# A decoder layer with sixteen-head attention, a quantised product and 32 experts: the dense part rewritten as two halves side by side

**Trace summary.** The page is one execution under the profiler, slowest core; times in us unless marked ns, Lnnn a source line. Parts: engine busy times, 40 slices in busy tenths (PEclk is TensorE's granted clock), DMA queues, the critical chain, the costliest instruction groups (busy, mean ns, idle before and its releaser), DMA issues. The chain is left out here.

```text
span 1646.6 us, 29604 instructions
## 1 busy us (share of the span) xinstructions
PE 1193.6 (72%) x8392; PEld 673.7 (41%) x8393; DVE 855.4 (52%) x2452; ACT 550.5 (33%) x1042; POOL 911.4 (55%) x670
## 2 busy tenths in 40 slices
PE   0867376596756877568532029898989999999997
PEld 0433243343333343334322015454555555555554
DVE  3253466936669266692676145444544444444453
ACT  2224044050440504405052024343433434334443
POOL 0167435774357753587344626566565666566664
PEclk9989788798887978779755559999999999999999
DMA  8455415553174621755104667878887788877776
GB/s 253 103 198 193 147 39 135 173 191 131 39 160 163 206 100 39 135 192 192 58 1 58 123 190 154 206 177 188 222 190 185 182 216 176 210 131 142 142 138 93
DMA packets 159148, 245.78 MB, mean 149 GB/s; under 512 B 22208, under 2 KB 99200, under 8 KB 159024
## 3 DMA queue, kind: packets, MB, share of 16 engines
q1 hardware_dynamic: 113616, 152.11, 31.6%
q0 software_dynamic: 41104, 84.24, 26.4%
q10 hardware_dynamic: 4352, 8.45, 1.9%
HBM read 142.54 MB, written 90.24 MB: 141 GB/s over the span
## 5 line engine op out<-in xcount | busy, mean ns | idle before, releaser
L1179 POOL DMA_INDIRECT out<-y,idx_s x160 | 254.2, 1588 | 207.6 <-issue 86.9
L1439 PE MATMUL ps<-wbuf,hT 128*128 (+1 forms) x800 | 217.3, 383 | 0.0
L1416 PE MATMUL ps<-wbuf,xT 128*128 x640 | 211.0, 330 | 0.2 <-issue 0.2
L1417 PE MATMUL ps<-wbuf,xT 128*128 x640 | 211.1, 330 | 0.0
L1418 PE MATMUL ps<-wbuf,xT 128*128 x640 | 210.7, 329 | 0.0
L1165 POOL DMA_INDIRECT xg<-x_rows,idx_g x160 | 157.1, 982 | 67.3 <-issue 30.2
L1331 DVE SCALAR_TENSOR_TENSOR h<-th,ps 128x192 f32<-128x192 f32 x160 | 56.5, 353 | 228.0 <-ACT th L1195 227.7
L1195 ACT ACTIVATE th<-ps 128x192 f32<-128x192 f32 x160 | 52.8, 330 | 313.0 <-PE ps L1418 313.0
L389 POOL DMA_INDIRECT table<-pay,pos x128 | 124.6, 973 | 41.7 <-issue 41.7
L406 POOL TENSOR_TENSOR wst<-fw,wscb 128x1536 f16<-128x1536 f32 x28 | 77.1, 2754 | 117.6 <-DMA split_w<-wst 77.5
L1327 DVE COPY xT<-ps 128x1024 f16<-128x1024 f16 x160 | 109.2, 682 | 12.5 <-PE ps L1394 11.9
(11 more groups left out here) (251 smaller groups left out, 2523.8 us busy)
## 6 DMA issues: line engine op xcount, KB each, us to landing
wbuf<-split_w SPq DMA_DIRECT2D x224, 160.0 KB
split_w<-wst SPq DMA_DIRECT2D x28, 768.0 KB, 5.7
split_w<-wst SPq DMA_DIRECT2D x28, 512.0 KB, 4.1
fw<-w SPq DMA_DIRECT2D x28, 384.0 KB, 3.5
fw<-v SPq DMA_DIRECT2D x28, 384.0 KB, 4.6
act<-w SPq DMA_DIRECT2D x28, 256.0 KB, 3.6
act<-w SPq DMA_DIRECT2D x56, 128.0 KB, 3.8
xa<-x_in SPq DMA_DIRECT2D x4, 1024.0 KB, 9.5
```

The lines of the kernel that those rows point to most:

```text
L1179: nc.gpsimd.indirect_dma_start(out, bass.IndirectOffsetOnAxis(ap=idx_s[:, r:r + 1], axis=0), y[:, r, :], None, compute_op=ALU.add).then_in ...
L1416: nc.tensor.matmul(o, hi, w_hi, start=(k == 0), stop=False)
L1417: nc.tensor.matmul(o, hi, w_lo, start=False, stop=False)
L1439: m = nc.tensor.matmul(ps[:, Y + p, :], l, r, start=(n == 0), stop=(n == 4))
```

**Timings so far.**

- time before, median of 3 runs: 1652.28 us (1643.49 to 1663.32)
- the profiled execution: its own time / its span: 1648.46 us / 1646.6 us
- busy over the span: PE, DVE, POOL, ACT: 72%, 52%, 55%, 33%
- granted TensorE clock, mean: 0.876 of full speed
- 0 to 900 us: the first half, four batches
- 1100 to 1300 us: in the second half: PE 187.78 of 200 us busy, clock 0.97

**Reference program.**

```python
x = x + attention(layernorm(x), wq, bq, wk, bk, wv, bv, wo, bo)   # causal, linear position bias
x = x + quantised(layernorm(x), fside, ctx)                       # one pair of weights per batch
x = x + experts(layernorm(x), wg, w1, v1, w2)

def smooth_quant_linear(x, w):                 # x [T, D], w [O, D]
    s = sqrt(max(colmax|x|, EPS) / max(colmax|w|, EPS)); s = max(s, EPS)
    xs, ws = x / s, w * s
    x_scale = max(rowmax|xs|, EPS) / 127; w_scale = max(rowmax|ws|, EPS) / 127
    return clip(round(xs / x_scale)) @ clip(round(ws / w_scale)).T * x_scale * w_scale.T

def quantised(x, gate_up, down):
    gate, up = split(smooth_quant_linear(x, gate_up), 2)
    return smooth_quant_linear(silu(gate) * up, down)

def experts(x, wg, w1, v1, w2):                # 2048 tokens, 32 experts, 8 for each token, F = 192
    scores = softmax(x @ wg.T); weights, idx = top_k(scores, 8); weights /= sum(weights)
    for each choice (token t, expert e, weight c), grouped by expert:
        out[t] += c * ((silu(x[t] @ w1[e]) * (x[t] @ v1[e])) @ w2[e])
```

**Modification.** The first half is written as stages. Stage b runs the back of batch b (quantised product, last layer norm, logits, routing) and the front of batch n = b + 1 (layer norm, projections, maxima, scores, values, output product) in one interleaved order on each engine. The stages are b = -1 (front alone), 0, 1, 2 and 3 (back alone). The front uses PSUM banks 0 to 5, the back 6 and 7. Projections run in the order q, v, k. Eight experts are split in each stage (none are left for the second half); ScalarE makes the rounded value and GpSimd the remainder. Scores are exponentiated in five units of 512 columns for each pair of heads. The start loads the first input ahead of the weights. In the second half the lists of the first eight tiles are read one by one, each as soon as the choices that can be in it are written, and the other lists are fetched behind them.

```diff
-EB = 7
-LATE = E - B * EB
+EB = 8
+SOON = 8
+UNITS = 5
...
         @block.sync
+            def stage(b, back, last=False):
+                n = b + 1
+                load13(n * EB)
+                load2(n * EB)
...
+                store_and_load(n, 0)
+                attention_operands(n, 0)
+                store_and_load(n, 1)
+                store_and_load(n, 2)
+                attention_operands(n, 1)
+                for j in range(3, 6):
+                    store_and_load(n, j)
...
+                store_and_load(n, 6)
...
+                store_and_load(n, 7)
...
         @block.gpsimd
+            def weights_lo(n, j):
+                pool.wait_ge(ew_hi.sem, ew_hi.at(n, 2 * j + 1))
+                nc.gpsimd.tensor_tensor(wst13[:, :, 1, :], w13f[:, :, :], wst13[:, :, 0, :], ALU.subtract).then_inc(ew_lo13.sem, 1)
+                pool.wait_ge(ew_hi.sem, ew_hi.at(n, 2 * j + 2))
+                nc.gpsimd.tensor_tensor(wst2[:, :, 1, :], w2f[:, :, :], wst2[:, :, 0, :], ALU.subtract).then_inc(ew_lo2.sem, 1)
...
         @block.scalar
+            def weights_hi(n, j):
+                act_e.wait_ge(ew13_ld.sem, ew13_ld.at(n, 2 * j + 2))
+                act_e.wait_ge(ew13_st.sem, ew13_st.at(n, j))
+                nc.scalar.copy(wst13[:, :, 0, :], w13f[:, :, :]).then_inc(ew_hi.sem, 1)
+                act_e.wait_ge(ew2_ld.sem, ew2_ld.at(n, 3 * j + 3))
+                act_e.wait_ge(ew2_st.sem, ew2_st.at(n, j))
+                nc.scalar.copy(wst2[:, :, 0, :], w2f[:, :, :]).then_inc(ew_hi.sem, 1)
...
         @block.tensor
+            def stage(b, back, more):
+                n = b + 1
...
+                if back:
+                    turned(b, 1, 1)
+                    weight_steps(b, 1)
+                    turned(b, 1, 0)
...
+                if more:
+                    pe.wait_ge(qk_lo_ok.sem, qk_lo_ok.at(n, 8))
+                    pe.wait_ge(op_ld.sem, op_ld.at(n, 24))
+                    score_maxima(n, range(4))
+                    maxima_rows(n, 0)
+                    score_maxima(n, range(4, 8))
+                if back:
+                    linear(b, 1, (0, 1))
+                if more:
...
+                    scores(n, 1, range(UNITS))
+                if back:
+                    linear(b, 1, (2, 3))
+                if more:
+                    values(n, 0)
...
+                    scores(n, 5, range(UNITS))
+                if back:
+                    final_columns(b, (0, 1))
+                if more:
+                    values(n, 4)
+                    scores(n, 6, range(UNITS))
+                    values(n, 5)
+                if back:
+                    final_columns(b, (2, 3))
+                if more:
+                    scores(n, 7, range(UNITS))
+                    values(n, 6)
+                if back:
+                    logits(b)
+                if more:
+                    values(n, 7)
+                if back:
+                    ranks(b)
+                if more:
+                    attention_out(n)
...
 def expert_part(...):
...
+            scatter_choices(0)
+            for k in range(1, TOPK):
+                scatter_choices(k)
+                gather(k - 1)
+            for k in range(TOPK):
+                pool.wait_ge(s_scat[k], 16 * NT)
```

More of the change, by code:

```diff
@@ L252, in dense_part @@
         cw_dram = ctx_w.rearrange("b (t p) d -> b p t d", p=P)
[L256 to L260, removed]
+        O_BANK, DEN_BANK = 4, 5
+        KIND = ("q", "v", "k")
+        W_OF = {"q": 0, "k": 1, "v": 2}
         block = ctx.enter_context(nc.Block())
@@ L345, in _ @@
+            stage(-1, False)
+            with sp.Fori(0, B - 2) as b:
+                stage(b, True)
+            stage(B - 2, True, last=True)
             sp.wait_ge(ew13_st.sem, ew13_st.at(B, 0))
@@ L425, in _, with columns_hi @@
+            stage(-1, False, True)
+            pool.wait_ge(init_st.sem, 48)
             with pool.Fori(0, B - 1) as b:
-                batch(b, True)
-            batch(B - 1, False)
+                stage(b, True, True)
+            stage(B - 1, True, False)
         @block.scalar
         def _(act_e):
+            def columns_hi(n):
+                for k in range(KD):
+                    act_e.wait_ge(ta_mm.sem, ta_mm.at(n, k + 1))
+                    nc.scalar.copy(t_hi[:, k, :], bank[k]).then_inc(ta_hi_ok.sem, 1)
@@ L655, in link, with residual, linked @@
+            def residual(n):
+                dve.wait_ge(xbo_ok.sem, xbo_ok.at(n, 4))
+                for t in range(NT):
+                    dve.wait_ge(wo_mm.sem, wo_mm.at(n, t + 1))
+                    nc.vector.tensor_tensor(x1[:, t, :], bank[t], x1[:, t, :], ALU.add).then_inc(x1_ok.sem, 1)
+            def linked(b, first):
+                step = [first]
                 def link(i):
@@ L718, in route_rest, with stage @@
                 nc.vector.tensor_scalar(tokf[:, :], tokf[:, :], float(S), None, ALU.add).then_inc(r_tok.sem, 1)
+            def stage(b, back, more):
+                n = b + 1
+                if back:
+                    dve.wait_ge(x1_ok.sem, x1_ok.at(b, 4))
+                    moments(b, 0)
+                if back and more:
+                    moments_a(n)
+                if back:
+                    column_maxima(b, range(6))
+                    dve.wait_ge(x3_lo.sem, x3_lo.at(b, 0))
+                    normed(b, 0)
+                if more:
+                    if back:
+                        normed_a(n)
+                    columns_lo(n)
+                if back:
+                    column_maxima(b, range(6, 10))
+                    smoothing(b, 0)
+                    scaled_rows(b, 0, 1)
+                if more:
+                    projected(n, (0, 1))
+                if back:
+                    scaled_rows(b, 0, 0)
+                if more:
+                    projected(n, (2,))
+                if back:
+                    clip(b, 0, 1)
+                    weight_steps(b, 0)
+                if more:
+                    projected(n, (3,))
+                if back:
+                    clip(b, 0, 0)
+                    weight_steps_out(b, 0)
+                    for t in range(NT):
+                        linear_out(b, 0, t)
+                    activated(b)
+                    column_maxima(b, (10, 11))
+                    smoothing(b, 1)
+                if more:
+                    projected(n, (8,))
+                if back:
+                    scaled_rows(b, 1, 1)
+                if more:
+                    projected(n, (9,))
+                if back:
+                    scaled_rows(b, 1, 0)
+                if more:
+                    projected(n, (10,))
+                if back:
+                    clip(b, 1, 1)
+                    weight_steps(b, 1)
+                if more:
+                    projected(n, (11,))
+                if back:
+                    clip(b, 1, 0)
+                if more and not back:
+                    dve.wait_ge(bo_mm.sem, 1)
+                    nc.vector.tensor_tensor(b_o[:, :], b_o[:, :], bank[6], ALU.add).then_inc(bo_ok.sem, 1)
+                if more:
+                    row_maxima(n, range(4))
+                if back:
+                    weight_steps_out(b, 1)
+                if more:
+                    row_maxima(n, range(4, 8))
+                if back:
+                    for t in range(NT):
+                        linear_out(b, 1, t)
+                    for t in range(NT):
+                        dve.wait_ge(l_ok.sem, l_ok.at(b, 4 + t + 1))
+                        nc.vector.tensor_tensor(x1[:, t, :], o32[:, t, :], x1[:, t, :], ALU.add).then_inc(x2_ok.sem, 1)
+                    dve.wait_ge(x2_ok.sem, x2_ok.at(b, 4))
+                    moments(b, 1)
+                    normed(b, 1)
+                    final_lo(b, range(KD))
+                    route(b)
+                if more:
+                    inverse(n)
+                if back and not more:
+                    route_gates(b)
+                if more:
+                    if back:
+                        route_gates(b)
+                    attention_out(n)
+                if back:
+                    route_rest(b)
+                if more:
+                    residual(n)
@@ new lines, in _, with turn_block, columns, projected @@
+            cols = lambda a: [a[:, k, :] for k in range(KD)]
+            def turn_block(dst, src, k):
+                for t in range(NT):
+                    i = nc.tensor.transpose(dst[:, t * P:(t + 1) * P], src[:, t, k * P:(k + 1) * P], eye32[:, :])
+                return i
+            def columns(n):
+                pe.wait_ge(xa_ok.sem, xa_ok.at(n, 4))
+                for k in range(KD):
+                    turn_block(bank[k], xa, k).then_inc(ta_mm.sem, 1)
+            def projected(n, items):
+                for i in items:
+                    kind, g = KIND[i // 4], i % 4
+                    w = W_OF[kind]
+                    if i == 0:
```

(134 more changed lines are left out.)

1232 lines of the change are left out of this document (618 added, 614 removed).

**Forecast.** It took the dense half to be bound by a chain of short waiting steps, no engine full. Terms 66 + 15 + 30 - 5 = 106 us off 1652 gave 1546 us, range 1485 to 1620.

**Outcome.** Run time went up by 7.0%.

| | before | after |
|---|---|---|
| time, median (range) | 1647.88 us, 4 runs (1633.51 to 1663.32) | 1758.83 us, 4 runs (1753.11 to 1763.57) |
| ratio after / before, 95% interval | | 1.0703 (1.0617 to 1.0789) |
| the profiled execution: time / span | 1648.46 / 1646.6 us | 1763.57 / 1761.7 us |
| busy: PE, DVE, POOL, ACT | 72%, 52%, 55%, 33% | 70%, 47%, 45%, 35% |
| granted TensorE clock, mean | 0.876 | 0.848 |

What follows compares the result with a forecast made beforehand.

Steps and rivals of the forecast that it cites:

- the chain: Dense half: no engine is full; one batch is a chain of short steps waiting for each other, period 202.0 us.
- 22 us of it are kept for each of three batches, 66 us: Dense half: last layer norm, logits and routing, 23 us, run beside the next batch's attention, saving 66 us in all.
- the strongest way to be slower: Dense half: ScalarE's in-order rounding makes store and operand waits hold the chain; about 1700 us; slower by over 1% 0.10.
- the rival: The strongest way to be slower: ScalarE's in-order waits add 100 us or more, gain lost; slower by over 1% 0.10.
- the start gains 15 us: Start, before batch 0's maxima: loading the input first and projections waiting for less save some 15 us, an estimate.
- the last batch gains nothing: End of the dense half: the last batch has nothing beside it, so no gain is counted.
- the expert half gains 25 us: Second half: tile 8 starts 30 us sooner, less about 5 us for four more experts' weights loaded in the loop.
- the term of 30 us: Expert half: tile 8 expected some 75 us after 906.44 instead of near 1011, 30 us sooner.
- The 5 us for the four experts: Expert half: four more experts' weights, loaded in the loop instead of prepared ahead, cost about 5 us.

**Why the prediction was wrong.**

The forecast was 1546 us, 106 us faster; the kernel took 1758.83 us, 7% longer than before. The main cause: the splitting of the expert weights in its new places, above all ScalarE's rounding, which stands between the steps of the chain and each time first waits in order for a load and a store. With all splitting left out a stage of the dense half took 202.7 us, with it 242.9: 40.2 us in each of three stages, 121 us, and 29 us more in the start. Together that is 150 us (149.7 between the spans, 1761.7 and 1612.0, and 137.1 between the medians), more than the whole loss of 115.1 us between the profiled executions. Taking the rounding off ScalarE alone brought 19.9 us a stage back; moving five of the eight roundings later in the same stream, with the same work, 17.6 us; one load and one store on SyncE placed ahead of two waits that had nothing to do with them, 13.6 us. These overlap and are not to be added. How the 40.2 us divide between ScalarE's waits and the rest of the splitting stays open: with the rounding on GpSimd at the new places a stage still took 20.3 us more than without any splitting, and VectorE was busy 16.5 us longer in one part of it.

The gain that was forecast was missing too: even with no splitting at all a stage took 202.7 us, against 204.5 in the kernel before, which splits seven experts in it.

Step by step:

- That nothing is full, and that one batch is a chain of short steps that wait for each other: right. That is why a wait of 7 to 11 us on an engine that is busy 35% of the time could cost so much: the chain goes through that engine's one stream.
- That the last layer norm, logits and routing, 23 us, leave the chain, and 22 us of it are kept for each of three batches, 66 us: this step failed. They did leave their place, where the time to the first score maximum fell from 32.4 to 11.1 us. But measured without the splitting, a stage was 202.7 us with this tail beside the attention and 202.4 with it ahead of the maxima: no gain in the mean instead of 22 us (6.4 us gained in the first stage, 3.6 and 3.5 lost in the others). Two prices were put at nothing. The maxima were to start as soon as their operands are there, and the operands were late: TensorE waited 6.9 to 12.9 us for their transfer in the kernel without splitting and 5.9 to 7.9 us in the changed one, where the tail ahead of the maxima had covered it. And the attention and the output, which the tail entered, became 10.6 and 4.1 us longer in the one stage that was cut. Whether the overlap would bring as little beside a split that waits elsewhere was not run.
- That the waits for stores which GpSimd bore in private, 77.5 us, and more behind them would hold the chain, about 1700 us: this was given as the strongest way to be slower, and it is what happened. The time of 1700 us was short by 59 us: ScalarE's waits for the stores came to 184.1 us at the larger of the two roundings alone. The row for such waits was on the page before, 77.5 us of idle time at GpSimd's rounding; in a sum by the stream which would bear it, it belongs in the terms and not in the rival.
- That the start gains 15 us: it took 191.3 us instead of 188.6. The first score maximum of batch 0 came at 94.40 us, against 83.91 before and 80.39 with the splitting left out. The kernel before splits nothing until 91.04 us, so only 3.5 us of a gain are shown there without splitting on either side. The whole start took 162.4 us without splitting; the kernel before, which splits in the rest of its start, was not run without, so the size of the gain stays open.
- That the last batch gains nothing: it lost 10.1 us, and 110.3 us without splitting (109.8 with) say that splitting is not the reason. 8.3 of them lie between the last clip and the end of the first product, 18.5 us against 10.2, where the 16 matmuls took 6.34 us at a granted clock of 0.54 for that stretch, before 3.63 us at 0.72. That the two banks left for this half cause it is argued from the order, not shown.
- That the expert half gains 25 us (tile 8 sooner by 30, less 5 for four more experts' weights loaded in the loop): it gained 13.0. Tile 8 was reached 93.3 us after the plan began, before 103.4: 10.1 us sooner. The mechanism was right, and the term of 30 us was too large: GpSimd stood 7.76 us before its first gather, 3.83 us for the last scatters to land before it could fetch the other lists, and 7.40 us for the writes of the first results. The 5 us for the four experts do not show in the whole of the half.

**What to carry to other kernels.**

Work that waits for transfers may be moved to an engine with idle time only if that engine's stream isn't the chain's: count every wait it brings as if the chain bore it, and look for the row that says how long the old engine waited at that place. Before work is moved beside another stage, price what it does to that stage, its matmuls and its waits, and not only the gap that it leaves, and look whether the operands of what follows are there once it is gone; an experiment that leaves the side work out (here 202.7 against 202.4 us) prices the overlap by itself. Place a load ahead of waits that don't concern it, in the queue that issues it.

**What the runs showed of the hardware.**

Elementwise instructions of GpSimd made short VectorE instructions wait for whole ones. With the rounding put back on GpSimd, four instructions with two inputs of 128x256 float32 values in SBUF began at 478.03 us, while GpSimd ran three instructions that ended at 479.53, 481.56 and 483.81; VectorE finished at 484.44. One line of that trace, with all four:

```profile
L811 DVE SCALAR_TENSOR_TENSOR act<-act,o x4: 412/1943/2335, 478.0 to 484.0; 128x256 f32<-128x256 f32 x4
```

The shortest took 412 ns, the median 1943, the longest 2335: three of four had to wait, each for about one instruction of GpSimd, and the last ran freely. Without splitting the same four took 1.43 us together. VectorE instructions that read PSUM, such as the product of 128x512 values at 444.57 us, took 2.47 us for four beside GpSimd's rounding, as they did without it. The Trainium skill, "SBUF — State Buffer", section "Who interferes with whom", says that a VectorE instruction with two SBUF inputs contends with a GpSimd instruction that reads SBUF, and that the ports which the two share are an exclusive lock. The trace agrees, with 412 ns for the instruction that met none and up to 2335 for those that did. A share of VectorE's busy time is therefore no measure of its work: 56.16 us here and 39.63 us without GpSimd's work were for the same part of a stage.

TensorE's granted clock was lower in the parts where it waited: 0.50, the lower of its two levels (1.2 GHz), in the 11.1 us before the maxima of the kernel after, in which it was busy 2.92 us; 0.74 in the maxima behind it, against 0.91 before. With the splitting left out it was 1.00 in the attention, 0.89 with it.
